# Values of batches 1 to 3 in natural rows, set in place by transfers; statistics, queries and the queue of SP in another order

## The chip, the cores and the metric

The program runs on the 8 cores of one Trainium2 chip, each core on 256 of the 2,048 tokens, with no exchange between cores (each recomputes what it needs of all four batches). The metric is the device time of the slowest core in microseconds. Names used below: PE is the matmul engine (TensorE) and PEld its weight loads, DVE is VectorE, ACT is ScalarE, POOL is GpSimd, SP is SyncE, which here only issues transfers; SPq and ACTq are the issuing instructions of a queue.

## What is computed

Two layers of cross attention with a mixture of experts behind each, with residuals:

```
x = x + xattn0(layernorm(x), ctx, ctx)     # 16 heads of 8, context of 154 rows, 96 channels
x = x + ffn0(layernorm(x))                 # top-1 of 8 experts, capacity 256 tokens each
x = x + xattn1(layernorm(x), ctx, ctx)     # 8 heads of 64
x = x + ffn1(layernorm(x))                 # top-4 of 16 experts by groups, and a shared one
# x: (4, 512, 128) f32; ctx: (4, 154, 96) f32
```

The capacity rule of ffn0 counts over all tokens in order, so every core computes the first attention for all four batches, though of the later layers only its own 256 tokens. The change lies wholly in the first attention.

## The kernel before, in words

**Jobs and beats.** The first attention is cut into 8 jobs (`JOBS`), job k being batch k//2 and half of the heads. A job has ten score tiles, and one tile of one job is a beat. Each engine walks the same list of beats, from `FIRST_BEAT` (-18) on; constants such as `MAX_AT`, `VALUES_AT` or `STATS_AT` say at which beat a step is put into each engine's own list. Engines then run their lists in order and wait for one another by semaphores. Beat 0 is job 0's first score, beat 10k job k's. Everything below beat 0 is the prologue.

**One job.** The row maxima come first: eight `maximum(k, m)` (two matmuls each on PE, one reduction L1267 on DVE, two pairs of PSUM banks in turn), at beats 10k-18 to 10k-9 (job 2 at beats 5 to 12, `THIRD_MAX_AT`). At beat 10k-7 PE turns the maxima (`maxima_turn`, L852), ACT negates them into `negm` (L536), and a transfer (`load_negated`, L359, 8 KB) writes them under the stacked queries `qst`, where they act as extra rows of the contraction, so that a score comes out with its maximum taken off. Score t of PE (L814) waits at a job's first tile for this transfer; ACT takes the exponential (L545). Units of eight matmuls (L827, beats +6, +9 and +11 of a job) multiply by the values `v0`; then come a turn (L859), a normalisation on DVE and, for batch 0, the router.

**Queries.** Batch 0 is computed directly into its stack. For batches 1 to 3: DVE statistics (`stats`, L1210 to L1215), POOL scaling (`rows_scaled`, L401 and L409), PE turn (`turn_in`, L711), ACT copy (L490), PE projection (`queries`, L739), ACT high half (L494), low half on DVE (L1227; for batch 1 by a matmul L941 and ACT L560), then SP writes both halves to DRAM (`write_queries`, three transfers L339) and reads them back stacked (`stack_queries`, two transfers L346, one for each half of the heads). The first maximum of job 4 (beat 22) waits for the first of batch 2's two stack transfers, that of job 2 (beat 5) for batch 1's. Batches 1 to 3 of the keys come back from DRAM likewise (`stack_keys`, four transfers L363).

**Values.** For each of four batches PE multiplies eight shifted windows of the context by the weights (`values_in`, L730, 16 matmul instructions of 36 columns a batch in two halves), so that the rows land in PSUM where the score tiles want them; ACT copies them into `v0` (L506, two instructions). Batch 1's are at beats -6 and -5, batch 2's at 0 and 1, batch 3's at 39 and 40.

**The queue of SP.** It is one list in program order. After the keys and batch 1's queries, each job k from 1 on has `load_negated(k)`, then for k = 1, 2 `load_queries(k + 1)` (three writes, two reads back), then for k = 1 the load of `xr` (L376, 1,024 KB, for batch 0's router at beat 28, after POOL L442 has added a bias to it), then from k = 2 on a quarter of `w_late` (L379, 596 KB).

Of the kernel before, what the change touches and what calls it, by code (L numbers as in the profile page):

```python
# [16 lines left out]
U32 = mybir.dt.uint32  # L17
# [3 lines left out]
B = 4  # L21
# [52 lines left out]
VALUES_AT = {(0, 0): -17, (0, 1): -16, (1, 0): -6, (1, 1): -5, (2, 0): 0, (2, 1): 1, (3, 0): 39, (3, 1): 40}  # L74
VALUES_IN = {0: -15, 1: -4, 2: 2, 3: 41}
# [11 lines left out]
VALUES_BANK = (5, 5, 0, 0)  # L87
ROUTER_IN, ROUTER_FOLD, VALUES_FOLD = -18, -17, -14
UNIT_AT = [6, 9, 11]
VAL_OUT, VAL_TURN, NORM = 11, 13, 14  # L90
# [73 lines left out]
def build(nc, x, xT, ctxT, w_kv, w_first, w_kv1, w_late, be, cf, cb, kones, out):  # L164
# [3 lines left out]
    with es:  # L168
        def sb(name, shape, dt=F32):
# [53 lines left out]
        v0 = sb("v0", [P, B, NG0, 2 * len(ENT), VW // 2])  # L223
        k1 = sb("k1", [P, PAIRS1, 2, NK])
        v1 = sb("v1", [P, len(WINDOWS), G1, HD1 + 1])

# [36 lines left out]
        folded = sb("folded", [P, PAIRS1, 2 * NK])  # L263
# [34 lines left out]
            "v0_ps v0_in wgc_ps wgc_in wogc_ps xr_bias "  # L298
# [17 lines left out]
        def _(sp):  # L316
# [73 lines left out]
        def _(pool):  # L390
# [3 lines left out]
            g.memset(ctx_wide[:, :, PAD_L + NK:], 0.0).then_inc(s["filled"], 1)  # L394
            pool.wait_ge(s["wk3"], len(KPART))
# [28 lines left out]
            g.memset(v0[:, 1:].rearrange("p b g e w -> p (b g e w)").bitcast(U32), 0).then_inc(s["filled"], 1)  # L424
# [30 lines left out]
        def _(act):  # L455
# [40 lines left out]
            def values_in(b):  # L496

                act.wait_ge(s["v0_ps"], b + 1)
                if b == 0:
                    act.wait_ge(s["cleared"], 3)  # L500
                else:
                    act.wait_ge(s["filled"], 5)
                win = ps[VALUES_BANK[b]][:, 0:len(WINDOWS) * NG0 * VS]\
                    .rearrange("p (m r g w) -> p r g m w", r=2, g=NG0, w=VS)
                for r in range(2):
                    a.activation(v0[:, b].rearrange("p g (m r) w -> p r g m w", r=3)[:, 2 * r, :, :, 0:VS], win[:, r],  # L506
                                 ACT.Copy).then_inc(s["v0_in"], 1)

# [169 lines left out]
        def _(pe):  # L678
# [35 lines left out]
            def values_in(b, half):  # L714

                if half == 0:
                    if b == 0:
                        pe.wait_ge(s["filled"], 2)
                        pe.wait_ge(s["qd_lo"], 2)
                    if b == 1:  # L720
                        pe.wait_ge(s["v_rows"], 1)
                        pe.wait_ge(s["v0_in"], 2)
                    if b == 2:
                        pe.wait_ge(s["a_neg"], 1)
                    if b == 3:
# [76 lines left out]
            def score(t):  # L802
# [14 lines left out]
            def unit(k, u):  # L817

                pe.wait_ge(s["a_exp"], JT * k + LAST_TILE[u] + 1)
                if u == 0:  # L820
                    pe.wait_ge(s["v0_in"], 2 * (k // 2 + 1))
                    if k:
                        pe.wait_ge(s["a_nrm"], k)
                for t, z in UNITS[u]:
# [3 lines left out]
                              v0[:, k // 2, 2 * (k % 2) + g, 2 * ENTRY[j, z]:2 * ENTRY[j, z] + 2]  # L828
# [4 lines left out]
            def maxima_turn(k):  # L833
# [6 lines left out]
                if k == 1:  # L840
                    pe.wait_ge(s["v0_in"], 6)
# [6 lines left out]
                if k == 5:  # L848
                    pe.wait_ge(s["v0_in"], 2 * B)
# [64 lines left out]
            for beat in range(FIRST_BEAT, LAST_BEAT + 1):  # L914
                if beat == 0:
                    pe.wait_ge(s["qd_low2"], 1)
# [26 lines left out]
                for (b, half), at in VALUES_AT.items():  # L943
                    if beat == at:
                        values_in(b, half)
                if beat in TURN_AT:
                    turn_in(TURN_AT[beat])
                if beat in QUERIES_AT:
                    pe.wait_ge(s["ld_wf"], 16)
                    queries(QUERIES_AT[beat])  # L950
                if beat == ROUTER_IN:
# [232 lines left out]
        def _(dve):  # L1184
# [47 lines left out]
            v.memset(v0[:, 0].rearrange("p g e w -> p (g e w)").bitcast(U32), 0).then_inc(s["cleared"], 1)  # L1232
# [407 lines left out]
```

## Time and profile before

| what | us |
|---|---|
| median of 3 runs | 159.16 (158.66 to 159.88) |
| the profiled execution | 158.15 |
| its span, slowest core (core 1) | 156.4 |
| spans of the eight cores | 152.3 to 156.4 |
| busy on that core: PE, DVE, ACT, POOL | 139.6, 107.5, 84.9, 34.9 |

The span runs from a core's first to its last instruction; the execution's time is 1.75 us longer. Matmul ends are modelled, so a PE shown busy is not PE at its peak. The granted clock is given as a share of the full 2.4 GHz.

### The profile page before, as it was taken

How to read it: one execution, taken by the hardware profiler on the slowest of the kernel's cores; microseconds unless marked ns; L12 is line 12 of the kernel's file. 1: busy time of each engine (PE TensorE's matmuls, PEld its weight loads, DVE VectorE, ACT ScalarE, POOL GpSimd, SP SyncE). 2: the span in 40 equal slices, each digit the busy share in tenths (PEclk: the TensorE clock that was granted, in tenths of full speed). 3: DMA queues.
4: the chain of work that ended last, by engine and by line, in shares of the span. 5: the costliest groups of instructions: out<-in, count | busy, mean ns of one | idle time of the engine just before them, and what ended most of it. 6: DMA issues, size and time to landing. Idle time of an engine off the chain costs nothing.

```text
span 156.4 us, 2669 instructions; the slowest of 8 cores (152.3 to 156.4 us)
## 1 busy us (share of the span) xinstructions
PE 139.6 (89%) x909; PEld 77.8 (50%) x909; DVE 107.5 (69%) x312; ACT 84.9 (54%) x186; POOL 34.9 (22%) x44
## 2 busy tenths in 40 slices
PE   6859968988898598989989999999999999999892
PEld 1523826633342143345444343223638689977791
DVE  5488696856985347498586797585666587354882
ACT  3438514575665256574475657877340569415920
POOL 5439980087910580000100000000000300001000
PEclk9999999999999879999999999999999999999999
DMA  4851215310258375005009004000000000000001
GB/s 88 221 189 21 81 29 117 113 48 0 69 144 234 131 221 161 33 0 162 0 2 302 17 3 123 0 6 0 0 0 0 4 0 0 0 4 2 0 0 34
DMA packets 7552, 10.01 MB, mean 64 GB/s; under 512 B 2060, under 2 KB 6148, under 8 KB 7412
## 3 DMA queue, kind: packets, MB, share of 16 engines
q1 hardware_dynamic: 6944, 9.33, 20.4%
q10 hardware_dynamic: 596, 0.53, 1.4%
q8 instruction: 7, 0.11, 0.3%
q14 instruction: 5, 0.04, 0.1%
HBM read 8.12 MB, written 1.67 MB: 63 GB/s over the span
## 4 chain that ended last, share of the span: by engine, by line
PE 64%; DVE 13%; DMA 9%; issue 4%; ACT 4%; POOL 3%; SPq 1%; DVEq 0%; POOLq 0%; ACTq 0%
PE banks L827 12%; PE banks L814 8%; PE banks L798 6%; DVE mx L1267 6%; DMA asked<-negm 4%; PE banks L730 4%; DMA xs<-x 3%; PE banks L1150 3%; PE banks L1085 3%; PE banks L1059 3%; PE banks L1179 2%; PE banks L750 2%; POOL xn L409 2%; PE banks L859 2%; PE banks L684 2%
## 5 line engine op out<-in xcount | busy, mean ns | idle before, releaser
L1267 DVE TENSOR_REDUCE mx<-banks 128x4 f32<-128x616 f32 x64 | 48.9, 795 | 21.1 <-PE banks L798 20.7
L545 ACT ACTIVATE pt<-banks 128x512 f32<-128x512 f32 x80 | 45.3, 594 | 24.1 <-PE banks L814 23.9
L814 PE MATMUL banks<-asked,keys 128*128 128x512 f16 x80 | 30.7, 388 | 3.8 <-DMA asked<-negm 2.5
L798 PE MATMUL banks<-keys,asked 128*128 128x308 f16 x128 | 27.6, 299 | 2.6 <-DVE mx L1267 2.5
L827 PE MATMUL banks<-pt,v 128*32 128x512 f32 x192 | 26.4, 623 | 0.3 <-DVE ao L1284 0.3
L814 PEld LDWEIGHTS banks<-asked,keys 128*128 128x128 f16 x80 | 8.1, 103 | 23.2 <-ACT pt L545 11.5
L798 PEld LDWEIGHTS banks<-keys,asked 128*128 128x128 f16 x128 | 11.8, 101 | 13.8 <-DVE mx L1267 5.4
L445 POOL TENSOR_TENSOR rstd<-ve,consts_f 128x2 f32<-128x2 f32 x3 | 2.2, 720 | 73.2 <-DVE ve L1215 56.9
L409 POOL TENSOR_SCALAR xn<-xs,mv,rstd 128x128 f32<-128x128 f32 x12 | 9.4, 794 | 0.3
L584 ACT ACTIVATE oT<-banks 128x512 f32<-128x512 f32 x8 | 4.8, 597 | 7.5 <-PE banks L827 7.5
L684 PE MATMUL banks<-zeros 128*128 128x512 bf16 x24 | 7.3, 441 | 1.2 <-DVE zeros L1230 1.2
L442 POOL TENSOR_SCALAR xr<-xr,w_first_s 128x2048 f32<-128x2048 f32 x1 | 5.4, 5446 | 9.1 <-DMA xr<-xT 9.1
L827 PEld LDWEIGHTS banks<-pt,v 128*32 128x32 f32 x192 | 3.9, 109 | 6.8 <-ACT pt L545 4.1
L401 POOL TENSOR_TENSOR rstd<-ve,consts_f 128x4 f32<-128x4 f32 x4 | 4.1, 1022 | 12.1 <-DVE ve L1215 12.0
L730 PEld LDWEIGHTS banks<-wvr,ctx_wide 112*128 112x128 f32 x48 | 5.8, 192 | 0.6 <-DVE xs L1361 0.5
L711 PE MATMUL banks<-consts_f,xn 128*128 128x128 f32 x16 | 3.3, 295 | 3.1 <-DVE xn L1222 1.9
L730 PE MATMUL banks<-wvr,ctx_wide 112*128 112x36 f32 x48 | 5.9, 272 | 0.1
L1210 DVE BATCH_NORM_STATS2 st<-xs 128x6 f32<-128x128 f32 x20 | 4.4, 278 | 2.0 <-DMA xs<-x 2.0
L1391 DVE TENSOR_TENSOR mxr<-banks,lnT 128x256 f32<-128x256 f32 x8 | 3.4, 422 | 2.4 <-PE banks L889 2.2
L859 PE MATMUL banks<-consts_f,oT 128*128 128x128 f32 x32 | 4.9, 276 | 0.1
L1278 DVE RECIPROCAL rec<-banks 128x32 f32<-128x32 f32 x8 | 2.8, 349 | 3.2 <-PE banks L859 3.2
L1024 PEld LDWEIGHTS banks<-w_late_s,mxr 128*128 128x128 f32 x32 | 4.0, 191 | 1.7 <-issue 1.7
(229 smaller groups left out, 223.1 us busy)
## 6 DMA issues: line engine op xcount, KB each, us to landing
w_late_s<-w_late SPq DMA_DIRECT2D x4, 596.0 KB, 4.3
q_parts<-qp SPq DMA_DIRECT2D x9, 128.0 KB, 2.3
asked<-q_parts SPq DMA_DIRECT2D x6, 192.0 KB, 3.0
xs<-x SPq DMA_DIRECT2D x4, 256.0 KB, 7.5
xr<-xT SPq DMA_DIRECT2D x1, 1024.0 KB, 7.2
consts_b<-const_b SPq DMA_DIRECT2D x1, 608.0 KB, 6.3
wkv<-w_kv SPq DMA_DIRECT2D x1, 451.5 KB
k_parts<-kp SPq DMA_DIRECT2D x3, 115.5 KB
```

Source lines behind the costliest of these rows:

```text
L409: g.tensor_scalar(xn[:, b, i, :], xs[:, t, :], mv[:, t, 0:1], rstd[:, t:t + 1], ALU.subtract, ALU.mult).then_inc(s["ln_xnp"], 1)
L442: g.tensor_scalar(xr[:], xr[:], bo0c, None, ALU.add).then_inc(s["xr_bias"], 1)
L545: a.activation(pt0[:, t % PT, :], ps[SCORES[t % 2]], ACT.Exp, scale=SCALE0).then_inc(s["a_exp"], 1)
L584: a.activation(oT[:, k % 2, :], ps[VALUES], ACT.Copy).then_inc(s["a_oT"], 1)
L684: mm(ps[bank], zeros[:, 0:P], zeros[:], start=True, stop=True)
L730: last = mm(ps[VALUES_BANK[b]][:, w * n:(w + 1) * n], ctx_wide[:, b, WINDOW_AT[w]:WINDOW_AT[w] + P], weights[:, WINDOWS[w][1]], start=True ...
L798: last = mm(ps[MAXIMA[t % 2] + r][:, 0:2 * NK], qst[:, b, g, i * P:(i + 1) * P], kst[:, key_at(b, g), r * 2 * NK:(r + 1) * 2 * NK], start= ...
L814: mm(ps[SCORES[t % 2]], kst[:, key_at(b, g), j * P:(j + 1) * P], qst[:, b, g, :], start=True, stop=True).then_inc(s["a_s"], 1)
L827: last = mm(ps[VALUES][c:c + VW, :], v0[:, k // 2, 2 * (k % 2) + g, 2 * ENTRY[j, z]:2 * ENTRY[j, z] + 2] .rearrange("p a w -> p (a w)"), p ...
L859: last = transpose(ps[VALUES][:, q * P:(q + 1) * P], oT[:, k % 2, q * P:(q + 1) * P], ident)
L1059: last = mm(ps[MAXIMA[n % 2] + r][:, 0:2 * NK], rows1[:, i * P:(i + 1) * P], folded[:, 2 * g + r], start=True, stop=True)
L1267: v.reduce_max(mx[:, k % 2, :, m % 2, m // 2].rearrange("p (r a) -> p r a", r=2), banks[:, at:at + 2, 0:2 * NK].rearrange("p r (a k) -> p ...
```

## The change

**Values.** For batches 1 to 3 the windows go. PE computes the values of the three batches in their natural rows (`rows_values`): chunk 0 (context rows 0 to 127) at beat -13 and chunk 1 (rows 128 to 153) at beat -11, three fp32 products of 144 columns each. ACT copies each chunk into a staging tile `rv` (`rows_values_in`, beats -11 and -6). SP then sets them in place with eleven transfers inside SBUF (`set_values`), each for one window and chunk and all three batches, in runs of 256 bytes: six behind `load_negated(1)`, five behind `load_negated(2)`. `v0` gets the group index last, so a unit's weight load now reads elements 16 bytes apart. The first unit of job 2 waits for all eleven. POOL clears the padding of `rv` once, early.

**Order.** DVE's statistics of batch 2 move from beat 2 to beat -17. Batch 1's queries move on PE from beat -7 to -12, their low half from -4 to -10; batch 2's turn, projection and low half move from beats 7, 9, 11 to 5, 7, 9. Three filler matmuls (`stay_awake`) are added at beats -9, -3 and -2. On SP, `write_queries` and `stack_queries` are split: batch 1's writes go between the second and third key stack; `write_queries(2)` stays with job 1, but `stack_queries(2)` moves behind `load_negated(2)`, and `stack_queries(3)` behind `load_negated(3)`; the load of `xr` moves from job 1 to job 2, ahead of `stack_queries(2)`.

```diff
-VALUES_AT = {(0, 0): -17, (0, 1): -16, (1, 0): -6, (1, 1): -5, (2, 0): 0, (2, 1): 1, (3, 0): 39, (3, 1): 40}
-VALUES_IN = {0: -15, 1: -4, 2: 2, 3: 41}
+VALUES_AT = {0: -17, 1: -16}
+VALUES_IN = -15
+ROWS_VALUES, ROWS_VALUES_IN = (-13, -11), (-11, -6)
+EARLY_PIECES = 6
-STATS_AT = {2: 2, 8: 3}
-DIRECT_LOW, LOW1, LOW1_OUT = 2, -4, -4
+STATS_AT = {-17: 2, 8: 3}
+DIRECT_LOW, LOW1, LOW1_OUT = 2, -10, -10
-TURN_AT, TURNED_AT = {-14: 1, 7: 2, 15: 3}, {-13: 1, 8: 2, 16: 3}
-QUERIES_AT, HIGH_AT, LOW_AT = {-7: 1, 9: 2, 17: 3}, {-7: 1, 10: 2, 18: 3}, {11: 2, 19: 3}
+TURN_AT, TURNED_AT = {-14: 1, 5: 2, 15: 3}, {-13: 1, 6: 2, 16: 3}
+QUERIES_AT, HIGH_AT, LOW_AT = {-12: 1, 7: 2, 17: 3}, {-12: 1, 8: 2, 18: 3}, {9: 2, 19: 3}
+AWAKE_AT = {-9: 1, -3: 1, -2: 1}
+SLOT = {(j, a): 2 * ENTRY[j, a // 2] + a % 2 for j, a in WINDOWS}
+PIECES = [(j, a, c, max(P * j - a * NK, P * c, 0), min(P * (j + 1) - a * NK, NK, P * (c + 1)))
+          for j, a in WINDOWS for c in range(2)]
+PIECES = [(j, a, c, k0, k1) for j, a, c, k0, k1 in PIECES if k0 < k1]
...
-        v0 = sb("v0", [P, B, NG0, 2 * len(ENT), VW // 2])
+        v0 = sb("v0", [P, B, 2 * len(ENT), VW // 2, NG0])
...
+            def set_values(pieces):
+                for j, a, c, k0, k1 in pieces:
+                    at = a * NK - P * j
+                    sp.dma_start(v0[k0 + at:k1 + at, 1:, SLOT[j, a]].rearrange("p b w g -> p b (w g)"),
+                                 rv[c][k0 - P * c:k1 - P * c, :, a]).then_inc(s["rv_st"], 16)
...
-            for a in range(GH):
-                stack_keys(a)
-            load_queries(1)
+            stack_keys(0)
+            stack_keys(1)
+            write_queries(1, 0)
+            write_queries(1, 1)
+            stack_keys(2)
+            stack_keys(3)
+            stack_queries(1)
             for k in range(JOBS):
                 if k:
                     load_negated(k)
+                if k == 1:
+                    sp.wait_ge(s["rv_in"], 2)
+                    sp.wait_ge(s["filled"], 5)
+                    set_values(PIECES[:EARLY_PIECES])
+                if k == 2:
+                    set_values(PIECES[EARLY_PIECES:])
+                if k == 2:
+                    sp.dma_start(xr[:], xT).then_inc(s["ld_xr"], 16)
+                if 1 < k < B:
+                    stack_queries(k)
                 if 0 < k < B - 1:
-                    load_queries(k + 1)
-                if k == 1:
-                    sp.dma_start(xr[:], xT).then_inc(s["ld_xr"], 16)
+                    write_queries(k + 1, 0)
+                    write_queries(k + 1, 1)
...
+            for tile in rv:
+                g.memset(tile[:].rearrange("p b a n -> p (b a) n")[:, :, VS * NG0:], 0.0)
...
+            def rows_values(c):
+
+                pe.wait_ge(s["v_rows"], 1)
+                if c == 0:
+                    pe.wait_ge(s["qd_low2"], 1)
+                else:
+                    pe.wait_ge(s["v0_in"], 2)
+                n, m = H0 * VS, (P, NK - P)[c]
+                for b in range(B - 1):
+                    last = mm(ps[ROWS_VALUES_BANK[c]][0:m, b * n:(b + 1) * n], ctx[:, b + 1, P * c:P * c + m], wvr[:],
+                              start=True, stop=True)
+                last.then_inc(s["rv_ps"], 1)
...
                 if u == 0:
-                    pe.wait_ge(s["v0_in"], 2 * (k // 2 + 1))
+                    pe.wait_ge(s["v0_in"], 2)
+                    if k == 2:
+                        pe.wait_ge(s["rv_st"], 16 * len(PIECES))
...
-                              v0[:, k // 2, 2 * (k % 2) + g, 2 * ENTRY[j, z]:2 * ENTRY[j, z] + 2]
+                              v0[:, k // 2, 2 * ENTRY[j, z]:2 * ENTRY[j, z] + 2, :, 2 * (k % 2) + g]
...
-                if k == 1:
-                    pe.wait_ge(s["v0_in"], 6)
...
+                if beat in AWAKE_AT:
+                    pe.wait_ge(s["qd_low2"], 1)
+                    if beat > ROWS_VALUES[0]:
+                        pe.wait_ge(s["rv_in"], 1)
+                    stay_awake(SCORES[0], AWAKE_AT[beat])
```

## Rows read from the trace of the kernel before

**Rows 1.** Spans of all cores: core 2's span and mean granted clock.
```profile
core 2: 155.2 us, clock 1.000
```

**Rows 2.** Chain that ended last, in order of time: start, us, what.
```profile
45.79 6.79 DMA asked<-negm
```

**Rows 3.** Timeline of PE, core 1: start, us, line, shape, count, idle before.
```profile
49.10 1.06 PE L827 MATMUL banks<-pt,v 128*32 128x512 f32 x8
52.62 0.39 PE L814 MATMUL banks<-asked,keys 128*128 128x512 f16 x1 [2.46 <-DMA asked<-negm]
56.08 0.72 PE L798 MATMUL banks<-keys,asked 128*128 128x308 f16 x2
```

**Rows 4.** Timeline of PE, core 2, the same place.
```profile
53.09 0.39 PE L814 MATMUL banks<-asked,keys 128*128 128x512 f16 x1 [2.75 <-DMA asked<-negm]
55.38 0.43 PE L798 MATMUL banks<-keys,asked 128*128 128x308 f16 x2
```

**Rows 5.** Windows, core 1: busy PE, PEld, DVE, ACT, POOL, then clock, DMA share, GB/s.
```profile
23.00:27.00 4.00, 3.58 (x26) 2.46 (x26) 2.50 (x5) 1.86 (x5) 0.00 (x0) 1.00 0.52 113
50.00:53.00 3.00, 0.54 (x7) 0.23 (x4) 0.45 (x1) 0.17 (x1) 0.43 (x1) 1.00 0.70 243
53.00:56.00 3.00, 3.00 (x15) 0.60 (x13) 1.51 (x2) 1.28 (x3) 3.00 (x1) 0.58 0.10 24
56.00:60.00 4.00, 3.79 (x26) 1.84 (x24) 3.13 (x6) 3.22 (x7) 2.02 (x1) 0.89 0.74 239
```

**Rows 6.** Timeline of SP's queue, core 1.
```profile
21.04 3.28 SPq L363 DMA_DIRECT2D keys<-k_parts  x4
44.37 0.81 SPq L346 DMA_DIRECT2D asked<-q_parts  x2
45.22 0.45 SPq L376 DMA_DIRECT2D xr<-xT  x1
45.79 0.70 SPq L359 DMA_DIRECT2D asked<-negm  x1
```

**Rows 7.** DMA issues of the page: count, KB each, us to landing.
```profile
w_late_s<-w_late SPq DMA_DIRECT2D x4, 596.0 KB, 4.3
xr<-xT SPq DMA_DIRECT2D x1, 1024.0 KB, 7.2
```

**Rows 8.** Timeline of ACT, core 1: batch 1's first negated maxima (job 2).
```profile
44.59 0.25 ACT L536 ACTIVATE negm<-banks 32x128 f16<-32x128 f32 x1
```

**Rows 9.** Timeline of DVE, core 1.
```profile
26.12 2.92 DVE L1267 TENSOR_REDUCE mx<-banks 128x4 f32<-128x616 f32 x4 [1.18 <-PE banks L798]
30.17 0.86 DVE L1210 BATCH_NORM_STATS2 st<-xs 128x6 f32<-128x128 f32 x4
32.67 1.51 DVE L1267 TENSOR_REDUCE mx<-banks 128x4 f32<-128x616 f32 x2 [1.01 <-PE banks L798]
36.96 0.80 DVE L1267 TENSOR_REDUCE mx<-banks 128x4 f32<-128x616 f32 x1 [1.43 <-PE banks L798]
75.69 0.80 DVE L1267 TENSOR_REDUCE mx<-banks 128x4 f32<-128x616 f32 x1 [2.05 <-PE banks L798]
78.56 0.80 DVE L1267 TENSOR_REDUCE mx<-banks 128x4 f32<-128x616 f32 x1 [0.50 <-PE banks L798]
```

**Rows 10.** Chain again: a small product, a projection, batch 3's windows.
```profile
18.94 0.22 PE banks L961 x2
37.40 0.92 PE banks L739 x2
72.98 1.08 PE banks L730 x8
75.65 0.82 PE banks L730 x8
```

**Rows 11.** Timeline of PEld, core 1: the weight loads of one unit.
```profile
33.04 0.16 PEld L827 LDWEIGHTS banks<-pt,v 128*32 128x32 f32 x8 [0.26 <-ACT pt L545]
```

**Rows 12.** Timeline of POOL, core 1: the bias onto `xr`.
```profile
52.57 5.45 POOL L442 TENSOR_SCALAR xr<-xr,w_first_s 128x2048 f32<-128x2048 f32 x1 [9.08 <-DMA xr<-xT]
```

More of the change, by code:

```diff
@@ L222, in build @@
         qst = asked[:].bitcast(F16).rearrange("p (b g n) -> p b g n", b=B, g=NG0)
-        v0 = sb("v0", [P, B, NG0, 2 * len(ENT), VW // 2])
+        v0 = sb("v0", [P, B, 2 * len(ENT), VW // 2, NG0])
         k1 = sb("k1", [P, PAIRS1, 2, NK])
         v1 = sb("v1", [P, len(WINDOWS), G1, HD1 + 1])
+        folded = sb("folded", [P, PAIRS1, 2 * NK])
+        rv = [tile[:].rearrange(form)[:, 0:(B - 1) * H0 * (VW // 2)].rearrange("p (b a n) -> p b a n", b=B - 1, a=GH)
+              for tile, form in ((v1, "p w g d -> p (w g d)"), (folded, "p r k -> p (r k)"))]
         st = sb("st", [P, B * QT, 6])
@@ L494, in query_high, with values_in, rows_values_in @@
                 a.activation(qp[:, b, 0, :], ps[QUERIES_BANK[b]][:], ACT.Identity, bias=bq0).then_inc(s["q0_hi"], 1)
[L496 to L504, printed above, removed]
+            def values_in():
+                act.wait_ge(s["v0_ps"], 1)
+                act.wait_ge(s["cleared"], 3)
+                win = ps[VALUES_BANK][:, 0:len(WINDOWS) * NG0 * VS]\
+                    .rearrange("p (m r g w) -> p r m g w", r=2, g=NG0, w=VS)
                 for r in range(2):
-                    a.activation(v0[:, b].rearrange("p g (m r) w -> p r g m w", r=3)[:, 2 * r, :, :, 0:VS], win[:, r],
+                    a.activation(v0[:, 0].rearrange("p (m r) w g -> p r m g w", r=3)[:, 2 * r, :, :, 0:VS], win[:, r],
                                  ACT.Copy).then_inc(s["v0_in"], 1)
+            def rows_values_in(c):
+                act.wait_ge(s["rv_ps"], c + 1)
+                rows, n = slice(0, (P, NK - P)[c]), (B - 1) * H0
+                a.activation(rv[c].rearrange("p b a (w g) -> p (b a) g w", g=NG0)[rows, :, :, 0:VS],
+                             ps[ROWS_VALUES_BANK[c]][rows, 0:n * VS].rearrange("p (n g w) -> p n g w", g=NG0, w=VS), ACT.Copy)\
+                    .then_inc(s["rv_in"], 1)
             turned(0)
@@ L547, in _ @@
             for beat in range(FIRST_BEAT, LAST_BEAT + 1):
-                for b, at in VALUES_IN.items():
-                    if beat == at:
-                        values_in(b)
+                if beat == VALUES_IN:
+                    values_in()
+                for c in range(2):
+                    if beat == ROWS_VALUES_IN[c]:
+                        rows_values_in(c)
                 if beat in TURNED_AT:
@@ L942, in _ @@
                        skip_group_check=True).then_inc(s["q1_sub"], 1)
-                for (b, half), at in VALUES_AT.items():
+                for half, at in VALUES_AT.items():
                     if beat == at:
-                        values_in(b, half)
+                        values_in(half)
+                for c in range(2):
+                    if beat == ROWS_VALUES[c]:
+                        rows_values(c)
                 if beat in TURN_AT:
```

40 lines of the change are left out of this document (13 added, 27 removed).

## The prediction

> **What bounds the kernel now.** I read the page first: PE is busy for 89% of the span and carries 64% of the chain that ended last, so the end is set by PE, and by what PE waits for. The chain in order of time then shows the largest single piece that is no engine's work: from 45.79 to 52.58 us it is the transfer of job 2's negated maxima [rows 2], which for 8 KB takes 6.79 us. The timeline of PE shows the wait itself: the last unit of job 0 ends at 50.16, and job 2's first score starts at 52.62 [rows 3]. SP's queue tells why: `load_negated(2)` was issued behind the two stack transfers of batch 2 (384 KB) and the 1,024 KB of `xr`, issued within 1.4 us ahead of it [rows 6]. `xr` landed 7.2 us after its issue at 45.22, so at 52.4, and the 8 KB just behind it [rows 2, 7]. A small transfer lands behind a large one that was issued ahead of it. The negated maxima were ready at 44.84 [rows 8], so 0.95 us of the 6.79 are no more than SP being late; the rest is the queue.
>
> All eight cores have this wait; two of them stand here. On core 1 alone the granted clock fell behind it: 0.58 of full over three us and 0.89 over the next four [rows 5], that is 3 x 0.42 + 4 x 0.11 = 1.7 us of clock lost, with PE between its two levels of 2.4 and 1.2 GHz. Core 2 waited 2.75 us and kept its clock [rows 1, 4]. Core 2 needed 2.29 us from job 2's first score to job 4's first maximum (beat 22) [rows 4]; core 1 needed 3.46 [rows 3].
>
> **The change, part by part.** *The wait for the negated maxima.* `load_negated(2)` is now issued with nothing large ahead of it: as soon as the maxima are negated. It lands long before beat 20. This wait, 2.46 us on core 1 [rows 3], goes.
>
> *What is late next.* `stack_queries(2)` is needed only two beats later, by job 4's first maximum at beat 22, and it now stands behind `load_negated(2)`, five transfers of `set_values` and all of `xr`. Before, it stood ahead of `xr` and PE never waited for it. So I date its landing:
>
> Ready time of the maxima. DVE reduces in a row from 36.96 up to the end of job 2's maxima, so they come earlier by as much as that row starts earlier. Before, DVE idled 1.01 us ahead of job 2's first maximum and 1.43 ahead of the fourth [rows 9], the first behind the statistics of batch 2 (four of 0.2 us and what follows, 1.3 us in all) and the stack of batch 1, the second because PE waited for POOL's scaling of batch 2. Both causes go: the statistics move to beat -17, POOL's scaling follows them long before beat 5, and batch 1's queries are written ahead of two key stacks instead of behind four. Against that the projection of batch 2, 0.92 us [rows 10], now lies ahead of the fourth maximum. 1.01 + 1.43 - 0.92 = 1.5; I take 1.4, between 0 (all of it lost in the prologue) and 2.4 (the projection hidden too). The maxima are ready at 44.84 - 1.4 = 43.4.
>
> Issues on SP. `load_negated(2)` 0.70 [rows 6]. Then five pieces of `set_values`, which the trace does not show. Like the negated maxima they go from SBUF to SBUF over three dimensions, so 0.70 + 0.04 between two; from 0.41 (one half of L346, 0.81/2) to 0.82 (one key stack, 3.28/4) [rows 6]. Five are 3.7 us, from 2.3 to 4.3. `xr` is issued at 43.4 + 0.75 + 3.7 = 47.85. The pieces' own packets are no bound: in the windows from 23 to 27 us the DMA engines were busy 0.52 x 4 x 16 = 33 engine-us [rows 5] while the key stacks' 1,152 packets passed, at most 29 ns each, and the five late pieces have 696, or 1.3 us over 16 engines.
>
> Landing. `xr` had 384 KB ahead of it before, which at 243 GB/s [rows 5] are 1.6 us: 7.2 - 1.6 = 5.6. From the quarter of `w_late`, 596 KB in 4.3 us [rows 7], and 428 KB more at the same rate, 6.1. I take 5.8: `xr` lands at 53.65. The first half of the stack, 192 KB more, is another 0.8: 54.4.
>
> PE reaches beat 22 at 50.16 - 1.4 + 2.29 = 51.05. It then waits 3.4 us. So the wait of 2.46 is not removed but moved by two beats and made longer; job 4's first maximum starts at 54.4, where core 1 at full clock would have had it at 52.62 + 2.29 = 54.9 and had it at 56.08.
>
> *The clock behind the new wait.* A wait of 2.46 us cost core 1 1.7 us of clock and one of 2.75 cost core 2 nothing. With 3.4 I take it that the slowest core pays 1.7 again; none and twice that (3.4) are the ends.
>
> *Windows removed.* Batch 3's at beats 39 and 40 cost PE 1.08 and 0.82 [rows 10]. PE is without gaps there and DVE waits for it, 2.05 and then 0.50 us [rows 9]. The first is gained whole. With the second gone DVE, whose own work lies back to back from 75.69, is the bound up to the normalisation: of 0.82 only the 0.50 of its idle time. 1.6 us, between 1.0 and 1.9. Batch 1's and batch 2's windows lie in the prologue, below.
>
> *Work added in the prologue.* Six products of 144 columns; the nearest is L961 with 128, 0.22 us [rows 10], so 1.4 us in all. With the projection (0.92) and the low half they now stand between job 0's last four maxima, which DVE takes in 4 x 0.75 (2.92 for four in a row [rows 9]): PE then bounds there, and I find job 0's last maximum 1.7 us later than before. Job 1's eight maxima have nothing between them any more: before, DVE idled 1.18 there and smaller gaps [rows 9]; now it needs 8 x 0.75 = 6.0 from 24.0 us, and ends at 30.0, where before it ended just ahead of the statistics at 30.17. Statistics at beat -17: 1.3 us while DVE waits for PE, of which some 0.2 shows. The three filler matmuls, 0.22 each, lie in waits for DVE. POOL's clearing of `rv` lies in a wait of its own. All this together costs nothing at job 2, and if its cover were gone it would be the 1.4 above, which is why I let that go down to 0.
>
> *Early pieces.* Six issues of 0.74, 4.4 us from about 32 on, stand before `write_queries(2)`, whose high half is then ready; the writes end near 40, and `load_negated(2)` is due at 43.4. Nothing waits. *Router.* `xr` lands 53.65, POOL needs 5.45 [rows 12]: 59.1. Beat 28 is now at 54.4 + 6 = 60.4. Slack 1.3.
>
> *Strided weight loads.* A unit's eight loads take 0.16 us in all [rows 11], from 32 elements in a row. The trace shows no weight load with elements 16 bytes apart. They lie ahead of matmuls of 1.0 us; I take nothing, and for the upper end the 0.16 doubled in all 24 units, 3.8 us.
>
> The Trainium skill's page "SBUF — State Buffer" (section "Door 1: The DMA port swizzle") states that an access pays whenever it crosses to a new line of 16 bytes, and wants two hits in a line. By it each of these 32 elements would be a line of its own, and the sum would be the forecast plus up to those 3.8 us. No row here shows it.
>
> **Sum**, against core 1's span of 156.4: beat 22 at 54.4; from there core 2 took 155.2 - 55.38 = 99.8 us at full clock; minus 1.6; plus 1.7 of clock: 154.3, so -2.1 us. The execution's time was 158.15, 1.75 above its span, and would be 156.05. The median of the runs is 159.16, 1.0 above this execution; minus 2.1 it is 157.1.
>
> **The rivals.**
> *A, the wait is short.* The pieces are issued at 0.41 each (-1.45) and no core loses its clock (-1.7). For it: L346 at 0.41 [rows 6], and core 2 kept its clock [rows 1]. Against: the rows with short runs and three dimensions take 0.70 and 0.82, and the wait is longer than any before. 157.1 - 1.45 - 1.7 = 153.9.
> *B, the new wait eats all.* Nothing gained ahead of job 2 (+1.4) and the clock lost for twice as long (+1.7) with pieces at 0.82 (+0.4): 160.6, no change by measure to slightly slower. For it: the new wait is longer than any that the trace shows. Against: DVE's idle times [rows 9] have causes that do go.
> *C, slower: the units' weight loads.* One mechanism, in 24 units: if the eight loads take 0.32 us and the extra lies before the unit's first matmul, +3.8, so 160.9, above 1% slower. It decides from 0.15 us a unit on. For it: the load of a unit waits for nothing but the exponential and starts with its matmul, so it is not prefetched. Against: eight loads already overlap, and matmuls of the other columns hide the later ones.
> *D, the wait moves not at all:* if a later transfer's completion does not queue behind `xr`, the stack lands with it or earlier, and both waits are gone: 51.05 instead of 54.4, 157.1 - 3.35 - 1.7 = 152.0. Against it stand the 6.79 us of 8 KB [rows 2].
>
> **How the numbers follow.** Forecast 0.42, A 0.15, B 0.22, C 0.14, D 0.07. The range takes in A and B: 153.8 to 160.7. Of the forecast's own spread, 155.6 to 158.6, a quarter lies within 1% of 159.16 (1.6 us, about what a measurement of this kernel can tell from no change). Faster by over 1%: 0.31 + 0.15 + 0.07 = 0.53. Within 1%: 0.11 + 0.17 of B, 0.28. Slower: 0.14 + 0.05, 0.19.
>
> **What would show it.** Right: the score at beat 20 waits for nothing, and the first L798 of job 4 is released by `asked<-q_parts` after 2 to 5 us of idle PE; `xr` is issued 3.7 us after `load_negated(2)` ends; a dip of the clock behind; L827's loads still 0.16 for eight. Wrong: no wait at job 4 (D), a unit over 1.07 us at full clock (C), or PE late in the prologue at job 2's first maximum, which I put at 31.

## The result and the profile after

| what | before | after |
|---|---|---|
| median of 4 runs each | 158.91 (158.52 to 159.88) | 160.73 (160.66 to 160.84) |
| the profiled execution, its slowest core | 158.15, 156.4 | 160.84, 158.9 |
| busy on that core: PE, DVE, ACT, POOL | 139.6, 107.5, 84.9, 34.9 | 137.9, 108.3, 85.5, 35.6 |

The ratio is 1.0124 [1.0096, 1.0151]: slower by 1.2%, where I had forecast 157.1 and a range up to 160.7. Single runs below came out far longer, with two or four cores at a clock of 0.81 to 0.85 (175.7 us of `xr_last`, 169.3 of `fixed_scale_first`); the ratios leave such runs out.

PE has less work and a longer span. Spans and mean granted clock of four of the eight cores:

```profile
core 0: 155.0 us, clock 0.978
core 2: 156.5 us, clock 0.977
core 6: 158.9 us, clock 0.977
core 7: 154.6 us, clock 0.989
```

Before, core 2 had 1.000 [rows 1] and six of the eight 0.997 or more; now every core has lost some clock. The slowest is core 6. Its first maximum starts at 14.61 us, that of core 1 before at 14.62, so the times of the two can be laid side by side. The timeline of PE at jobs 2 and 4:

```profile
49.70 0.39 PE L848 MATMUL banks<-asked,keys 128*128 128x512 f16 x1
51.79 0.39 PE L848 MATMUL banks<-asked,keys 128*128 128x512 f16 x1
58.63 0.70 PE L832 MATMUL banks<-keys,asked 128*128 128x308 f16 x2 [6.45 <-DMA asked<-q_parts]
60.28 1.06 PE L893 MATMUL banks<-consts_f,oT 128*128 128x128 f32 x4
```

The score at beat 20 (49.70) waits for nothing: the 2.46 us of [rows 3] are gone. Beat 22 (58.63) waits 6.45 us for the stack of batch 2. On the eight cores that wait is 3.85, 6.24, 4.97, 5.29, 6.41, 4.41, 6.45 and 3.94 us; before, their waits at job 2 were 1.0 to 2.75. Behind it the rows answer to [rows 5] (windows, core 6; the third figure from the end is the granted clock, the second the DMA share, the last GB/s):

```profile
53.00:56.00 3.00, 0.00 (x0) 0.00 (x0) 0.00 (x0) 0.01 (x1) 0.00 (x0) 1.00 0.90 287
56.00:60.00 4.00, 1.37 (x5) 0.74 (x6) 0.63 (x1) 0.21 (x1) 1.89 (x1) 0.52 0.98 329
60.00:63.00 3.00, 3.00 (x13) 1.74 (x11) 2.44 (x5) 1.40 (x4) 3.00 (x1) 0.50 0.18 73
63.00:66.00 3.00, 2.98 (x21) 1.26 (x19) 1.38 (x3) 1.56 (x4) 0.56 (x1) 1.00 0.55 150
```

PE is idle from 52.2 to 58.6; the clock falls to the lower level, 1.2 GHz, during the wait and stays there 4 us into the work (a turn L893 takes 1.06 where at full clock it takes 0.60). What is late is read from SP's queue, which answers to [rows 6]:

```profile
44.41 0.70 SPq L369 DMA_DIRECT2D asked<-negm  x1
45.16 0.89 SPq L361 DMA_DIRECT2D v<-v  x1
46.09 1.02 SPq L361 DMA_DIRECT2D v<-folded  x1
47.15 1.70 SPq L361 DMA_DIRECT2D v<-v  x2
48.89 0.82 SPq L361 DMA_DIRECT2D v<-folded  x1
49.75 0.52 SPq L394 DMA_DIRECT2D xr<-xT  x1
50.33 0.91 SPq L355 DMA_DIRECT2D asked<-q_parts  x2
51.28 3.36 SPq L348 DMA_DIRECT2D q_parts<-qp  x3
```

Five pieces of the values (L361) take 4.6 us, 0.92 each. Then comes `xr`, whose landing POOL's timeline dates, since POOL waits for nothing else:

```profile
58.11 5.45 POOL L467 TENSOR_SCALAR xr<-xr,w_first_s 128x2048 f32<-128x2048 f32 x1 [15.04 <-DMA xr<-xT]
```

That is 8.36 us behind its issue. The stack's first half is there 0.5 us later.

### The profile page after: what moved, and what is told of

It reads as the page before. It is cut to its first block, busy times and chain, and to the rows that moved or that the text cites. A ratio compares the mean times of both kernels' runs of the same rounds, so it can differ in the third digit from the quotient of the medians.

```text
span 158.9 us, 2616 instructions; the slowest of 8 cores (154.6 to 158.9 us)
## 1 busy us (share of the span) xinstructions
PE 137.9 (87%) x876; PEld 75.5 (48%) x876; DVE 108.3 (68%) x312; ACT 85.5 (54%) x182; POOL 35.6 (22%) x46
## 4 chain that ended last, share of the span: by engine, by line
PE 60%; DVE 16%; DMA 8%; ACT 5%; issue 4%; SPq 4%; ACTq 1%; POOL 1%; DVEq 0%; POOLq 0%
PE banks L863 11%; PE banks L848 9%; DVE mx L1309 7%; PE banks L832 6%; DMA asked<-q_parts 5%; DMA xs<-x 3%; PE banks L1192 3%; SPq L361 3%; PE banks L1127 3%; PE banks L1101 3%; PE banks L1221 2%; PE banks L784 2%; PE banks L893 2%; DVE st L1252 2%; PE banks L715 2%
## 5 line engine op out<-in xcount | busy, mean ns | idle before, releaser
L1309 DVE TENSOR_REDUCE mx<-banks 128x4 f32<-128x616 f32 x64 | 49.5, 824 | 22.3 <-PE banks L832 21.8
L832 PE MATMUL banks<-keys,asked 128*128 128x308 f16 x128 | 28.3, 304 | 9.9 <-DMA asked<-q_parts 6.5
L848 PE MATMUL banks<-asked,keys 128*128 128x512 f16 x80 | 31.2, 396 | 1.0 <-ACT pt L574 0.8
L715 PE MATMUL banks<-zeros 128*128 128x512 bf16 x27 | 8.2, 434 | 1.2 <-DVE zeros L1272 1.2
L863 PEld LDWEIGHTS banks<-pt,v 128*32 128x32 f32 x192 | 5.2, 147 | 6.4 <-issue 3.4
L426 POOL TENSOR_TENSOR rstd<-ve,consts_f 128x4 f32<-128x4 f32 x4 | 4.1, 1024 | 11.5 <-DVE ve L1257 11.4
L893 PE MATMUL banks<-consts_f,oT 128*128 128x128 f32 x32 | 5.4, 294 | 0.1
L1127 PE MATMUL banks<-v,pt 128*128 128x130 f32 (+1 forms) x40 | 4.8, 270 | 0.0
L1101 PE MATMUL banks<-folded,rows 128*128 128x308 f32 x16 | 4.8, 431 | 0.0
```

The costliest lines, as they stand in the source:

```text
L715: mm(ps[bank], zeros[:, 0:P], zeros[:], start=True, stop=True)
L832: last = mm(ps[MAXIMA[t % 2] + r][:, 0:2 * NK], qst[:, b, g, i * P:(i + 1) * P], kst[:, key_at(b, g), r * 2 * NK:(r + 1) * 2 * NK], start= ...
L848: mm(ps[SCORES[t % 2]], kst[:, key_at(b, g), j * P:(j + 1) * P], qst[:, b, g, :], start=True, stop=True).then_inc(s["a_s"], 1)
L863: last = mm(ps[VALUES][c:c + VW, :], v0[:, k // 2, 2 * ENTRY[j, z]:2 * ENTRY[j, z] + 2, :, 2 * (k % 2) + g] .rearrange("p a w -> p (a w)") ...
L893: last = transpose(ps[VALUES][:, q * P:(q + 1) * P], oT[:, k % 2, q * P:(q + 1) * P], ident)
L1101: last = mm(ps[MAXIMA[n % 2] + r][:, 0:2 * NK], rows1[:, i * P:(i + 1) * P], folded[:, 2 * g + r], start=True, stop=True)
```

## The experiments

The kernel before was measured again beside each group of experiments, and its medians went from 158.5 to 160.3; so the ratios to it are compared. Times in us.

**The queue: what is ahead of the stack.** First `xr` behind the stack.

```diff
-                if k == 2:
-                    sp.dma_start(xr[:], xT).then_inc(s["ld_xr"], 16)
                 if 1 < k < B:
                     stack_queries(k)
+                if k == 2:
+                    sp.dma_start(xr[:], xT).then_inc(s["ld_xr"], 16)
```

> The changed kernel with the load of xr moved behind the stack of batch 2 (pieces, stack, xr). Theory 1 (what job 4's first maximum waits for is the 1,024 KB of xr ahead of the stack): the stack is issued at 49.75 and lands after 3.0, at 52.8, so the wait of 3.9 to 6.5 us shrinks to under 1. xr then lands 8 us after 50.6, at 58 to 59, POOL takes 5.4, and the router's logits at beat 28 wait until about 64, where PE would be at 59: a new wait of 4 to 5 us, so a time of 157 to 158.5. Rival (it is the pieces' short packets that clog the queue): job 4's wait stays above 2 us.

Measured: median 163.1, ratio 1.027 [1.010, 1.044]. The wait at job 4 shrank to 0.4 to 1.3 on six cores, where the stack lands 2.9 to 3.7 us after its issue (5.9 to 8.5 in the kernel after), but PE then waited for the router's data. Timeline of PE, core 1:

```profile
51.78 0.44 PE L832 MATMUL banks<-keys,asked 128*128 128x308 f16 x2 [0.81 <-DMA asked<-q_parts]
63.94 0.66 PE L907 MATMUL banks<-xr,wgc 128*32 128x128 f32 x8 [6.57 <-POOL xr L467]
```

I had expected 4 to 5 us for this second wait and 157 to 158.5 in all; it was 5.6 to 6.8 on the six cores, and on core 1 the clock fell to 0.50 behind it. On these six the stack did wait for `xr`. Cores 0 and 2 still waited 3.55 and 4.44 at job 4, with nothing large ahead: there SP issued the stack at 51.6 and 51.3 instead of 48.7 to 49.5, it landed 6.0 and 6.9 later, and on core 0 the DMA share was 0.05 to 0.12 from 52 to 56 us. Why is open (more on this below). `xr` also has a due time of its own, with 5.45 us of POOL behind it. Neither order in this place is free, so `xr` has to leave earlier.

Second, `xr` issued in job 1 behind `write_queries(2)` (`xr_job1`), and with that also the stack ahead of the five pieces (`xr_job1_stack_first`):

```diff
+                if 1 < k < B:
+                    stack_queries(k)
                 if k == 2:
                     set_values(PIECES[EARLY_PIECES:])
-                if k == 2:
-                    sp.dma_start(xr[:], xT).then_inc(s["ld_xr"], 16)
-                if 1 < k < B:
-                    stack_queries(k)
                 if 0 < k < B - 1:
                     write_queries(k + 1, 0)
                     write_queries(k + 1, 1)
+                if k == 1:
+                    sp.dma_start(xr[:], xT).then_inc(s["ld_xr"], 16)
```

> The changed kernel with the load of xr moved into job 1, behind the writes of batch 2's queries (issued near 40.6); the five late pieces still stand ahead of the stack. Theory 1: xr is through by 48.8, the negated maxima land with it, before their need at 49.7; the stack is issued at 49.8, lands at 52.8, and job 4 waits under 1 us; no clock lost behind it; logits do not wait. 160.7 - 5.7 - 2.2 of clock = 152.8, from 152 to 154.5. Rival (pieces clog): a wait of over 2 us stays and the time is over 155.

> As xr_job1, and the stack of batch 2 also ahead of the five late pieces. Theory 1: no wait at job 4 at all; the pieces end near 50.6 and land by 52.5, before the first unit of job 2 near 55. 0.7 us less than xr_job1: near 152.2, from 151.5 to 154. If the eleven transfers were themselves late, the first unit of job 2 would now wait for them.

Measured: 154.70, ratio 0.982 [0.970, 0.995], a little above what I had allowed, with 0.3 to 1.5 of wait left and the stack landing 2.8 to 3.6 after its issue; and 153.01, ratio 0.971 [0.961, 0.980], with no wait at job 4 and the clock at 0.997 or more on seven cores. SP's queue of the latter, core 1:

```profile
40.14 0.58 SPq L399 DMA_DIRECT2D xr<-xT  x1
43.91 0.71 SPq L369 DMA_DIRECT2D asked<-negm  x1
44.66 0.95 SPq L355 DMA_DIRECT2D asked<-q_parts  x2
45.65 0.92 SPq L361 DMA_DIRECT2D v<-v  x1
```

The rest of the change stands in this version as it was; the loss of 1.2% comes from the queue's order.

**The same with the kernel before.** Is the gain the change's at all? In the kernel before `xr` was moved once behind `load_negated(2)` (`before_neg_first`), once right behind `load_negated(1)` (`before_xr_early`):

> The kernel before with one edit: the load of xr moves from ahead of load_negated(2) to behind it. Theory 1: the wait of 1.0 to 2.75 us at job 2's first score goes, and with it core 1's 1.7 us of clock; xr lands near 54, POOL ends near 59.4 and the logits at beat 28 (58 to 59.5 then) wait at most 1. 158.9 - 2.5 to 4 = 155 to 156.5. If the negated maxima were late for another reason the time stays at 158.9.

> The kernel before with only the load of xr moved, to right behind load_negated(1), 10 us earlier. Neither the negated maxima nor the stack then stand behind it, and POOL has it before the router. The wait at job 2 goes (1.0 to 2.75 us) and core 1's loss of clock: 155 to 156 us. This is the base against which values, statistics and queries of the change are to be read: the changed kernel with both waits gone took 153.0, so 2 to 3 us would be theirs.

Measured: 156.63, ratio 0.992 [0.987, 0.997], where the router waits 1.3 to 2.0 for POOL on five cores (I had expected 1 at most); and 154.74, ratio 0.980 [0.972, 0.988], where PE waits for neither transfer. So 2.0 of the 3% are to be had by moving one line. From the first maximum to the end a core at full clock needs 137.6 us there and 135.7 to 136.1 in `xr_job1_stack_first`: the rest of the change is worth 1.7 us (I had expected 2 to 3).

**How the landing divides.** Four edits of the kernel after: a quarter of `xr` (batch 0's 256 KB) ahead of the stack and the rest behind, POOL's bias in two steps (`xr_quarter_b`); all eleven pieces in job 1 (`after_all_early`, `EARLY_PIECES = 11`); batch 3's writes and the quarters of `w_late` one job later (`after_nothing_behind`); 26 filler matmuls in the wait (`after_awake`).

```diff
-                    sp.dma_start(xr[:], xT).then_inc(s["ld_xr"], 16)
+                    sp.dma_start(xr[:, 0:NQ], xT[:, 0:NQ]).then_inc(s["ld_xr"], 16)
                 if 1 < k < B:
                     stack_queries(k)
+                if k == 2:
+                    sp.dma_start(xr[:, NQ:], xT[:, NQ:]).then_inc(s["ld_c0"], 16)
...
```

> The kernel after, with the load of xr cut in two: the 256 KB of batch 0 stay where the whole was, ahead of stack_queries(2); the other 768 KB go behind it. POOL adds the bias in two steps. Theory (the stack waits for the bytes of xr that were issued ahead of it): from xr's issue to the stack's landing the kernel after needs 6 to 9 us; with a quarter of the bytes some 4 are left, so that the wait of PE at job 4's first maximum shrinks from 3.9-6.5 us to 1.5-3.0 on every core, the spread between the cores goes with it, the clock behind it holds on most cores, and the router of batch 0 waits for nothing: 2 to 3% below the kernel before. Rival 1 (the eleven small transfers inside SBUF delay the stack, not xr's bytes): the wait stays at 4 us or more on all cores, no faster than the kernel before. Rival 2 (the wait only moves on to POOL, as with xr behind the stack): the wait at beat 22 is short but POOL is late again for the router, no faster than before either.

> The kernel after with all eleven pieces of the values issued behind load_negated(1) and none behind load_negated(2). So xr is issued 4.6 us earlier and the stack directly behind it, as in the kernel after; nothing else is moved. Theory (the wait at job 4 is a sum: 4.6 us of issues for five pieces, then from xr's issue to its landing a fixed start of about 2 us, the bytes of xr, and what is issued behind it): xr leaves at 45.2 instead of 49.8, the stack lands 4 to 5 us earlier, and the wait of 3.9 to 6.5 us falls to 0 to 2.0; the clock holds: 154.5 to 156.5. Rival (the landing is bound by something later than the issues, such as the transfers of batch 3's queries and of w_late that share the DMA engines): the wait falls by less than 2.5 us, 157.5 or more.

> The kernel after with write_queries(3) moved from behind stack_queries(2) to behind load_negated(3), and the quarters of w_late each one job later, so that nothing follows xr and the stack of batch 2 on SP's queue while they are under way. In the kernel after the DMA engines moved 1,650 KB from 52.0 to 58.6 us on core 6, where xr and the half of the stack that PE waits for are 1,216 KB. Theory (what is issued behind shares the engines): the stack lands some 1.5 us earlier on the cores with the long wait, 4.5 to 5.0 instead of 6.2 to 6.5; 158.5 to 159.5. Rival (the queue is served in order and the later ones only follow): the waits stay 3.9 to 6.5 us, and the time within 0.5 us of the kernel after.

Measured, with the mean over the eight cores of the profiled execution of the wait at beat 22 and of the time from the issue of `xr` to POOL's start on it (`xr_quarter_b` ran on one chip and the two below it on another, each beside the kernel before):

| kernel | median | ratio | wait, mean (range) | issue to landing, mean (range) |
|---|---|---|---|---|
| before | | 1 | | 7.1 (6.0 to 8.4) |
| after | 160.73 | 1.012 | 5.2 (3.9 to 6.5) | 7.0 (5.8 to 8.4) |
| `xr_quarter_b` | 159.34 | 1.010 [1.005, 1.014] | 3.5 (2.4 to 4.6) | 5.3 (4.2 to 6.4) |
| `after_all_early` | 155.96 | 0.974 [0.965, 0.984] | 1.5 (0 to 3.4) | 7.7 (5.6 to 9.5) |
| `after_nothing_behind` | 160.91 | 1.015 [1.006, 1.025] | 4.7 (3.5 to 5.6) | 6.4 (5.4 to 7.2) |

The issues of the pieces carry over: without five of them ahead of it (`after_all_early`) `xr` leaves 3.7 us earlier in the mean (45.1 for 48.8), and the mean wait falls by 3.7. In `xr_quarter_b` three quarters of its bytes less take only 1.7 off the landing, which leaves a wait of 2.4 to 2.7 on four cores and of 4.3 to 4.6 on the others: my theory of the bytes held in direction and missed the size. All eight cores still lost clock (0.978 to 0.989), those with the short wait too, and the time moved by less than two measurements can tell. With nothing issued behind (`after_nothing_behind`), the mean landing is 0.7 shorter and the wait 0.5; I had expected 1.5 on the slow cores. The time did not move: on every core the wait still cost clock. Part of the remainder the windows of the kernel after show (core 6, columns as above):

```profile
50.00:51.00 1.00, 1.00 (x10) 0.54 (x12) 0.63 (x2) 0.87 (x2) 0.00 (x0) 1.00 0.11 20
51.00:52.00 1.00, 1.00 (x9) 0.10 (x1) 0.90 (x2) 0.29 (x2) 0.00 (x0) 1.00 0.00 0
52.00:53.00 1.00, 0.18 (x1) 0.00 (x0) 0.00 (x0) 1.00 (x2) 0.00 (x0) 1.00 0.45 49
53.00:54.00 1.00, 0.00 (x0) 0.00 (x0) 0.00 (x0) 0.01 (x1) 0.00 (x0) 1.00 0.69 172
54.00:55.00 1.00, 0.00 (x0) 0.00 (x0) 0.00 (x0) 0.00 (x0) 0.00 (x0) 1.00 1.05 393
```

`xr` is issued from 49.75 to 50.27, and from 51 to 52 no DMA engine moves a byte; the first come behind 52. Cores 1 and 4 have such a gap too. Core 0, which issued `xr` at 47.91, has none:

```profile
49.00:50.00 1.00, 1.00 (x10) 0.22 (x8) 1.00 (x2) 0.52 (x2) 0.00 (x0) 1.00 0.83 131
```

So on some cores over 2 us pass ahead of the first bytes, and a good part of the spread of the landing lies there. The Trainium skill's page "SBUF — State Buffer" (section "The DMA setup-cost knee") gives a transfer a fixed part of about 2 us beside its bytes, mostly at its completion; here the empty time lies at the start.

Which cores are late follows an order in three kernels, by the start of `xr` on each core's own time. In the kernel after the three that issue it first (47.8 to 48.1) land it in 5.8 to 6.2, and four of the other five in 7.7 to 8.4 (the fifth in 6.4). In `xr_quarter_b` the first four (48.2 to 48.6) take 4.2 to 4.6, the rest (48.7 to 49.6) 5.8 to 6.4. In `after_awake`, below, the first four (48.5 to 49.6) take 5.8 to 6.3, the rest 7.7 to 8.3. The kernel before and `after_all_early` have no such order. That the cores are in one another's way would fit it, and is not shown.

Fillers in the wait:

> The changed kernel with 26 filler matmuls (0.21 us each, 5.5 us) at the point where job 4's first maximum waits; the wait itself stays. Theory: behind the idle stretch every core runs at half clock for 4 to 5 us, which costs 2 to 2.5 us on top of the wait; with PE busy the granted clock stays at 1.00 and the time falls from 160.7 to 158.3 to 159. Rival: the low clock costs nothing because DVE and ACT bound there: time unchanged, clock 1.00.

Measured: 159.81, ratio 1.011 [1.002, 1.019], granted clock at 0.997 or more on seven cores. Core 2's windows, beside those of core 6 above:

```profile
56.00:60.00 4.00, 3.38 (x18) 1.40 (x17) 0.00 (x0) 0.00 (x0) 1.09 (x1) 1.00 0.99 313
60.00:63.00 3.00, 2.79 (x21) 1.54 (x22) 2.78 (x5) 2.17 (x5) 3.00 (x1) 1.00 0.53 215
```

From the release to the end this core needs 98.5 us (59.72 to 158.2), core 6 of the kernel after 100.3 (58.63 to 158.9). The lost clock costs 1.8 us on this comparison; the wait itself is the larger part. The median gained only 0.9, less than I had expected, and the ratios can't tell it from none: on four cores the fillers (5.78 us) outlast the wait, and core 2, which ends last in this execution, lost some clock at 14 us already (0.93) and had its stack 1.1 later than core 6 above.

**Strided weight loads.** The kernel before with the group index of `v0` last, and nothing else:

```diff
-        v0 = sb("v0", [P, B, NG0, 2 * len(ENT), VW // 2])
+        v0 = sb("v0", [P, B, 2 * len(ENT), VW // 2, NG0])
```

> The kernel before with only v0's layout changed, so that a unit's weight loads read elements 16 bytes apart. From the changed kernel's rows (147 ns a load for 109, a unit 1.10 us for 1.07) it should cost 0.03 us in each of 24 units: 0.7 us, 158.9 to 159.8. If weight loads were the bound (case C of the prediction) 3 us or more.

Measured: 159.29, ratio 1.003 [0.997, 1.009]. Groups of PEld on core 1, in the kernel before, in this kernel and in the kernel after (count, busy, mean ns of one):

```profile
L827 PEld LDWEIGHTS banks<-pt,v 128*32 128x32 f32 x192 | 3.9, 109 | 6.8 <-ACT pt L545 4.1 <-issue 2.5
```

```profile
L827 PEld LDWEIGHTS banks<-pt,v 128*32 128x32 f32 x192 | 5.2, 146 | 6.7 <-ACT pt L545 4.0 <-issue 2.5
```

```profile
L863 PEld LDWEIGHTS banks<-pt,v 128*32 128x32 f32 x192 | 5.2, 147 | 6.4 <-issue 3.4 <-ACT pt L574 2.9
```

A load takes 147 ns instead of 109, and a unit 1.09 us where it took 1.06: 0.03 in 24 units. From job 2's first score to the end cores at full clock need 102.6 to 102.7 us instead of 102.1 to 102.2.

**The statistics and the fillers.** On `xr_job1_stack_first`: statistics of batch 2 back at beat 2, with batch 2's steps at 7, 9 and 11 (`fixed_stats_late`); statistics at beat -14 (`fixed_stats_m14`); no fillers (`fixed_no_awake`, `AWAKE_AT = {}`).

> The variant xr_job1_stack_first (153.0) with the statistics of batch 2 back at beat 2 and batch 2's turn, projection and low half back at 7, 9, 11. If moving them earned what the prediction gave it (1.4 us), the time is 154 to 155. Rival, from the changed kernel's trace (job 0's maxima end 1 us later, because statistics at beat -17 and two reductions beside them are slow): the move earns half a us or nothing, 152.7 to 153.5.

> The version with xr in job 1 and the stack ahead of the pieces (153.0), without the three filler matmuls of the change. Theory (fillers keep the granted clock up in the prologue, where PE waits for DVE): some cores lose clock between 15 and 45 us as in the version with late statistics, 1 to 2 us: 154.0 to 155.0. Rival (they lie in waits and change nothing, as the prediction has them): 152.5 to 153.5, clocks at 1.00 on the clean cores.

> The same version with the statistics of batch 2 at beat -14 instead of -17. In the kernel after they stand at 17.8 us beside POOL's memsets, where one addition over 4 columns takes 2.2 us and the reduction behind it 2.0 for two; PE then idles 1 us for DVE. Theory (POOL's memset beside them is the cause): three beats later the addition takes 0.2 us and the reduction the usual 0.75, job 0's last maximum comes 1 us earlier and job 2's as well, if DVE stays back to back: 151.9 to 152.7. Rival (the long addition comes from something else, or the lost time is cover that PE needs anyway): 152.8 to 153.4.

Measured: 155.60, ratio 0.981 [0.972, 0.991]; 154.17, ratio 0.964 [0.960, 0.967]; 152.54, ratio 0.953 [0.948, 0.958]. With late statistics and queries a core at full clock needs 136.2 to 136.5 from its first maximum to the end, 0.5 more. Five cores lose clock (core 6 has 0.93 between 24 and 48 us) and need 137.8 to 138.1, 2 us more. So moving the statistics and batch 2's steps together earns 0.5 us and keeps the clock; which of the two keeps it is not shown. Without fillers the cores at full clock are as long as with them (149.7 to 150.7); the two slowest fell to 0.90 and 0.95 between 14 and 18 us, ahead of where the fillers stand (24 to 29 us on core 6 of the kernel after). Nothing here shows what the fillers bring.

At beat -17 a row stood out in the kernel after (timeline of DVE, core 6):

```profile
17.40 0.38 DVE L1255 BATCH_NORM_AGGREGATE mv<-st 128x2 f32<-128x6 f32 x4
17.81 2.23 DVE L1257 TENSOR_SCALAR ve<-mv 128x4 f32<-128x4 f32 x1
17.99 2.04 DVE L1309 TENSOR_REDUCE mx<-banks 128x4 f32<-128x616 f32 x2
38.53 0.17 DVE L1257 TENSOR_SCALAR ve<-mv 128x4 f32<-128x4 f32 x1
```

The same addition over four columns takes 2.23 us at 17.81 and 0.17 at 38.53. POOL's timeline beside it:

```profile
17.65 0.41 POOL L447 TENSOR_TENSOR blk<-wogc,consts_f 128x128 f32<-128x128 f32 x1
17.99 2.02 POOL L449 MEMSET v<- 128x2304 uint32 x1
20.07 2.65 POOL L451 MEMSET asked<- 32x3072 uint32 x1
```

It ends at 20.04, the memset at 20.01. With the statistics at beat -14 I expected the long addition to go. It moved along and ends with the next memset, at 22.09 and 22.06 (core 6, DVE and POOL):

```profile
18.02 0.80 DVE L1309 TENSOR_REDUCE mx<-banks 128x4 f32<-128x616 f32 x1 [0.28 <-PE banks L832]
20.05 2.04 DVE L1257 TENSOR_SCALAR ve<-mv 128x4 f32<-128x4 f32 x1
```

```profile
17.33 2.02 POOL L449 MEMSET v<- 128x2304 uint32 x1
19.41 2.65 POOL L451 MEMSET asked<- 32x3072 uint32 x1
```

From the first maximum to the end these cores need 135.3 to 135.6, 0.4 us less even so. So the third order, POOL's scaling of batch 2 ahead of both memsets:

```diff
+            rows_scaled(2)
             g.memset(v0[:, 1:].rearrange("p b e w g -> p (b e w g)").bitcast(U32), 0).then_inc(s["filled"], 1)
             pool.wait_ge(s["filled"], 5)
             g.memset(asked[KR:, NG0 * NQ // 2:].bitcast(U32), 0).then_inc(s["filled"], 1)
             pool.wait_ge(s["filled"], 6)
-            rows_scaled(2)
```

> The version with xr in job 1 and the stack ahead of the pieces, with POOL's scaling of batch 2 moved ahead of its two memsets L449 and L451, so that POOL idles while DVE makes the statistics at beat -17. In four traces the addition of the statistics (128x4) that lies beside one of these memsets ends within 0.1 us of the memset's end (17.81+2.23 and 17.99+2.02; with the statistics at beat -14 20.05+2.04 and 19.41+2.65). Theory (DVE's addition, from SBUF to SBUF, cannot run beside a memset of POOL and waits for its end): the addition takes 0.2 us, the reduction behind it 0.8 for one instead of 2.04 for two, and PE's wait of 0.95 before 20.1 shrinks to 0.3 or less; at job 2's first maximum up to 0.9 us come back if DVE's list stays full: 0 to 0.6% faster than the same version before. Rival (the long addition comes from DVE's own order or from the trace's dating): it keeps its 2.0 us.

DVE, then POOL, core 4:

```profile
16.69 0.17 DVE L1257 TENSOR_SCALAR ve<-mv 128x4 f32<-128x4 f32 x1
16.77 2.37 DVE L1309 TENSOR_REDUCE mx<-banks 128x4 f32<-128x616 f32 x3
```

```profile
21.16 2.02 POOL L450 MEMSET v<- 128x2304 uint32 x1
```

The addition takes 0.17 again (0.17 to 0.55 over the eight cores), and three reductions take little more than two did. From the first maximum to the last of job 0 the cores need 8.2 to 8.4 us instead of 8.9 to 9.2, and to the end 135.1 to 135.3 instead of 135.7 to 136.1: 0.7 us, carried through. The median, 153.04, ratio 0.967 [0.956, 0.978], doesn't show it, since the slowest core of the profiled execution (151.0 us, clock 0.988) is one that lost clock ahead of its first maximum. The Trainium skill's page "SBUF — State Buffer" (section "Who interferes with whom") has DVE and GpSimd share a pair of ports under an exclusive lock: a `tensor_scalar` can take it, a `tensor_reduce` on this chip never. This trace agrees: the reduction at 18.02 of `fixed_stats_m14` (core 6) lies inside the first memset, 17.33 + 2.02, and takes its usual 0.80.

## Why the prediction was wrong, by its own steps

- *The wait for the negated maxima goes.* Right: beat 20 waits for nothing.
- *A new wait at beat 22 for the stack, longer than the old one.* Right in place and releaser; 3.4 predicted, 6.45 measured on the core that sets the time, 5.2 in the mean. **This is the step that failed**, in the term "the stack lands at 54.4"; it landed at 58.6. Its parts:
  - *Negated maxima ready at 43.4, gain 1.4.* ACT's negation starts at 44.14, 0.45 earlier than [rows 8]: 1.0 too early in the sum. The idle times of [rows 9] came back under other names: 1.14, 0.64, 0.81 and 0.54 ahead of job 2's first four maxima. And job 1's maxima end at 30.98 where I had 30.0, 0.7 of it from the addition held up by the memset, as `fixed_scale_first` shows. "Statistics at -17, some 0.2 shows" priced an operation by its row in a place where POOL idled.
  - *Pieces at 0.74.* 0.92, above my upper bound of 0.82: 0.9 us over five.
  - *Landing of `xr` 5.8.* 8.36 on core 6: 2.6 us, the largest miss. I had taken 1.6 off core 1's 7.2 for the 384 KB ahead of it that go. The means, 7.1 before and 7.0 after, show that almost nothing came off. And the spread, 6.0 to 8.4 over the eight cores, was there to be read in the trace of before; I dated one core's transfer, where the time is that of the slowest.
  - *Half of the stack 0.8 behind.* 0.5.
  - Together 1.0 + 0.9 + 2.6 - 0.3 = 4.2, which is 58.6 - 54.4.
- *Clock lost behind the wait, 1.7.* 1.8, right in size, but on every core and not on one. Rival A had hoped for no loss at all; no core escaped.
- *Windows removed, -1.6; strided loads nothing.* From the release to the end core 2 with fillers needs 98.5, where 99.8 - 1.6 = 98.2 were predicted and the strided loads add up to 0.5. Both hold within 0.5. The page "SBUF — State Buffer" of the Trainium skill, cited there on 16-byte lines, has the sign right (147 ns against 109), and rival C, which would have needed 0.15 us a unit, falls with 0.03.
- *Router, slack 1.3.* `xr` was ready at 63.6, and the router came at 66.4, later by the same wait: right in kind.
- *The sum.* 58.63 + 100.3 = 158.9 for the span, against 154.3: 4.2 from the landing, 0.4 from there to the end.

Rival B ended at 160.6, nearest to the result, by part of its terms: nothing gained ahead of job 2 was two thirds true and pieces at 0.82 nearly; the clock was lost once, not twice, and the landing was in none of its terms. That its sum came so near is luck: a loss it had too much of stands in for one it lacked. Rival D, that no wait would remain, falls; that the stack's landing queues behind `xr` is shown by `xr_job1` (2.8 to 3.6 us after the issue on all eight cores, instead of 5.9 to 8.5) and by six cores of `xr_last`.

## What to carry to other kernels

Here a wait taken from one semaphore went to the next in the queue. Before reordering, list every transfer behind the moved one with its due time, and give each the landing of the slowest core, not of one. A large load belongs where the queue has nothing due behind it for its whole landing; here one line, `xr` right behind job 1's negated maxima, gave 2% on the kernel before; the same load in job 1, with the stack ahead of the pieces and the rest of the change, gave 3%. And price an operation that moves by its new neighbours: the addition of 0.17 us took 2.2 there.

## What was not expected of the hardware

- A 1,024 KB load lands 5.8 to 8.4 us after its issue on cores that run the same program, with or without 384 KB ahead of it; 256 KB in the same place 4.2 to 6.4, in two clusters of four cores. The clusters go with the order of issue in three kernels and not in two others; what parts them (another core's transfers at the same time, for one) stays open: no run separated it.
- Issuing a transfer inside SBUF of short runs costs SP 0.92 us; five of them held `xr` and the stack back by 4.6 us.
- A DVE addition of four columns takes 0.17 us, and 2.0 to 2.3 when POOL's memset runs beside it: it ends within 0.1 us of the memset.
- In the kernel before a PE idle for 1.0 to 2.75 us at job 2 kept its clock on seven cores of eight; in `before_group_last` 2.2 to 2.6 us cost three cores their clock and left it to two. In `xr_quarter_b` idle times of 2.4 to 2.7 us let it fall on all four cores that had them, and in the kernel after those of 3.85 us and more on all eight, to the lower level. From the release to the end these eight then need 99.9 to 100.7 us, against 98.5 at full clock: 1.4 to 2.2 of loss.
